# The recurrence stage's state update, moved from VectorE to ScalarE and TensorE

**Profiler page.** The page is one execution under the profiler, slowest core; times in us unless marked ns, Lnnn a source line. Parts: engine busy times, 40 slices in busy tenths (PEclk is TensorE's granted clock), DMA queues, the critical chain, the costliest instruction groups (busy, mean ns, idle before and its releaser), DMA issues. The chain is left out here.

```text
span 8121.9 us, 217686 instructions
## 1 busy us (share of the span) xinstructions
PE 7231.2 (89%) x74510; PEld 5288.9 (65%) x74510; DVE 6749.7 (83%) x8153; ACT 4754.7 (59%) x10889; POOL 5820.1 (72%) x3400
## 2 busy tenths in 40 slices
PE   8799999999999999999999999799999988888863
PEld 4577777777777777777777777444444435555542
DVE  7799999999999999999999999423232329999976
ACT  7778778778887787888877877211111113333320
POOL 1499999999999999999999999300000006777644
PEclk9999999999999999999999999899999998888875
DMA  6500000000000000000000000212211222222224
GB/s 208 157 1 16 16 8 8 16 13 4 16 16 0 16 16 0 16 16 0 17 16 0 16 5 0 81 74 92 88 72 72 93 77 88 88 85 86 86 84 155
DMA packets 198187, 389.94 MB, mean 48 GB/s; under 512 B 26224, under 2 KB 51888, under 8 KB 186544
## 3 DMA queue, kind: packets, MB, share of 16 engines
q1 hardware_dynamic: 189088, 370.45, 13.7%
q10 hardware_dynamic: 8976, 17.83, 0.6%
HBM read 208.52 MB, written 179.70 MB: 48 GB/s over the span
## 5 line engine op out<-in xcount | busy, mean ns | idle before, releaser
L494 POOL TENSOR_TENSOR scan_hc<-scan_h,scan_cb 128x1024 f32<-128x1024 f32 x2048 | 4776.3, 2367 | 103.0 <-PE scan_y L617 81.7
L659 DVE TENSOR_TENSOR_SCAN scan_h<-scan_a,scan_carry,scan_u 128x512 f32<-128x512 f32 x4096 | 4800.3, 1256 | 15.8 <-PE scan_u L606 8.0
L553 ACT ACTIVATE scan_a<-scan_dt,scan_aneg 128x512 f32<-128x512 f32 x4096 | 2658.3, 708 | 7.4 <-ACT scan_yo L533 7.4
L606 PE MATMUL scan_u<-scan_dg,scan_v 64*128 64x128 f32 x32768 | 2379.8, 285 | 313.3 <-DVE scan_h L659 269.5
L606 PEld LDWEIGHTS scan_u<-scan_dg,scan_v 64*128 64x128 f32 x32768 | 1990.4, 187 | 793.2 <-DVE scan_h L659 556.2
L617 PE MATMUL scan_y<-scan_ident,scan_hc 128*128 128x128 f32 x16408 | 2251.8, 280 | 14.3 <-ACT scan_yo L533 9.9
L617 PEld LDWEIGHTS scan_y<-scan_ident,scan_hc 128*128 128x128 f32 x16408 | 1758.2, 140 | 272.9 <-ACT scan_yo L533 15.7
L524 ACT ACTIVATE scan_dg<-scan_half,scan_bt 128x64 f32<-128x64 f32 x4096 | 1139.0, 341 | 5.9 <-DVE scan_onward L645 5.2
L164 POOL TENSOR_TENSOR mid_r<-mid_ve,mid_half_neg 128x4 f32<-128x4 f32 x32 | 32.4, 1012 | 1288.0 <-DVE mid_ve L132 797.7
L545 ACT ACTIVATE scan_carry<-scan_h,scan_onward 128x4 f32 (+1 forms) x1008 | 302.9, 300 | 934.3 <-DVE scan_h L659 934.2
L809 DVE TENSOR_TENSOR mid_x<-mid_x,mid_pa 128x512 f32<-128x512 f32 x64 | 44.1, 688 | 432.8 <-PE mid_pa L918 432.8
(11 more groups left out here) (212 smaller groups left out, 7246.5 us busy)
## 6 DMA issues: line engine op xcount, KB each, us to landing
scratch_y<-scan_yo ACTq DMA_DIRECT2D x17, 1024.0 KB, 4.3
pre_x<-in_x SPq DMA_DIRECT2D x16, 1024.0 KB, 5.7
scratch_dt<-pre_dt SPq DMA_DIRECT2D x16, 1024.0 KB, 5.8
scratch_vr<-pre_vr SPq DMA_DIRECT2D x16, 1024.0 KB, 4.7
scan_dt<-scratch_dt SPq DMA_DIRECT2D x16, 1024.0 KB, 5.3
scan_v<-scratch_vr SPq DMA_DIRECT2D x32, 512.0 KB, 7.6
mid_yr<-scratch_y SPq DMA_DIRECT2D x16, 1024.0 KB, 7.0
mid_x<-in_x SPq DMA_DIRECT2D x16, 1024.0 KB, 8.2
```

Source lines behind the costliest of these rows:

```text
L494: pool.tensor_tensor(hc[:, q].rearrange("p n (r j) -> p n r j", j=P), h[:, q].rearrange("p n (r j) -> p n r j", j=P), cb[:, bass.ds(b * NS ...
L553: ins = act.activation(a[:, q, n, :], dt[:, par, q, :], ACT.Exp, scale=aneg[:, q, bass.ds(m * 2 + n, 1)])
L606: mm = pe.matmul(u_ps[:, q % 2, g, k * HP:(k + 1) * HP, :], v[row, par, k, q, :], dg[row, buf, k], start=True, stop=True)
L659: ins = dve.tensor_tensor_scan(h[:, q, n, :], a[:, q, n, :], u_ps[:, q % 2, :, :, n].rearrange("p g t -> p (g t)"), carry[:, q, bass.ds(m ...
```

**Old kernel.**

| | before |
|---|---|
| time, median of 3 runs | 8120.26 us (8118.91 to 8121.44) |
| the profiled execution's own time | 8123.72 us |
| its span | 8121.9 us |
| VectorE busy over the span | 6749.7 us (83%) |
| TensorE matmuls busy | 7231.2 us (89%) |
| GpSimd busy | 5820.1 us (72%) |
| ScalarE busy | 4754.7 us (59%) |
| state update on VectorE, first and last start | 6716.7 and 7861.6 us |
| its instructions | 256, median 334 ns |

**Reference program.**

```python
def step(state, inp):                      # for each token t; 8 heads of 64
    k_t, v_t, w_t, r_t = inp
    kv = k_t[..., :, None] * v_t[..., None, :]
    state = (1.0 - w_t)[..., :, None] * state + kv
    out = jnp.einsum('bhd,bhde->bhe', r_t, state)
    return (state, out)
state0 = jnp.zeros((Bv, H, HS, HS), x.dtype)
state, outs = jax.lax.scan(step, state0, (kT, vT, wT, rT))
y = outs.transpose(1, 0, 2, 3).reshape(Bv, Tv, Cv) @ Wo.T
```

**Modification.** ScalarE scales the old state of the item's sequence by `total` into a new tile `sd`. TensorE multiplies `sd` by the identity into `su_ps`, with the first of the four products opening the bank, and the sums of keys times values are then added onto it. ScalarE copies the bank back to `s`. VectorE's four instructions are gone, and the waits that named them now name the ScalarE's counter `act_s`.

```diff
--- before.py
+++ after.py
@@ -1025,7 +1025,7 @@
         kz = sb("kz", [P, 2, C // 4, 3 * SUB])
 
         ats = sb("ats", [P, 2, Q, P]); k8t = sb("k8t", [P, Q, P])
-        ot = sb("ot", [P, Q, P]); s = sb("s", [P, 2, Q, P])
+        ot = sb("ot", [P, Q, P]); s = sb("s", [P, 2, Q, P]); sd = sb("sd", [P, Q, P])
         x3 = sb("x3", [P, D]); xo = sb("xo", [P, 2, D]); xf = sb("xf", [P, D]); sg = sb("sg", [P, D // 8, 9]); signs_of = sg[:, :, 0:8]; pr = sb("pr", [P, D])
         wo = sb("wo", [P, Q, D]); gam = sb("gam", [P, D]); bet = sb("bet", [P, D])
         NT = D // 8
@@ -1067,8 +1067,10 @@
 
         act_a = Count(sem("act_a"), 4)
 
-        after = Count(sem("after"), 17)
-        S_STATE, S_X3, S_VE, S_RT, S_XF, S_OH = 1, 2, 6, 11, 13, 17
+        after = Count(sem("after"), 16)
+        S_X3, S_VE, S_RT, S_XF, S_OH = 1, 5, 10, 12, 16
+
+        act_s = Count(sem("act_s"), 2)
 
         pool_b = Count(sem("pool_b"), 3)
 
@@ -1221,7 +1223,7 @@
             def totals(i, par, m):
                 totaled.begin(i)
 
-                after.wait(pool, i - 2, S_STATE)
+                act_s.wait(pool, i - 2, 1)
                 totaled.inc(join(LEVELS - 1, par))
 
             def flip(i, par, m):
@@ -1264,12 +1266,6 @@
             def state(i, par, m):
                 after.begin(i)
 
-                pe_b.wait(dve, i, B_STATE)
-                totaled.wait_all(dve, i)
-                for q in range(Q):
-                    last = dve.scalar_tensor_tensor(out=s[:, par, q, :], in0=s[:, par, q, :], scalar=total[:, par, q:q + 1], in1=su_ps[:, q, :], op0=ALU.mult, op1=ALU.add)
-                after.inc(last)
-
                 pe_b.wait_all(dve, i)
                 dve.wait_ge(ins_b[par], (m + 1) * 32)
                 act_r.wait(dve, i - 1, R_KEPT)
@@ -1351,6 +1347,7 @@
         @block.scalar
         def _(act):
             act_a.start(act)
+            act_s.start(act)
             act_r.start(act)
             moved.start(act)
             diagonal.start(act)
@@ -1386,6 +1383,21 @@
                 pe_b.wait(act, i, B_KEYS)
                 act_a.inc(act.copy(k8t[:], kt_ps))
 
+            def faded(i, par, m):
+                act_s.begin(i)
+
+                pe_b.wait(act, i - 1, B_STATE)
+                totaled.wait_all(act, i)
+                act_s.wait_all(act, i - 2)
+                for q in range(Q):
+                    last = act.activation(sd[:, q, :], s[:, par, q, :], ACT.Identity, scale=total[:, par, q:q + 1])
+                act_s.inc(last)
+
+            def new_state(i, par, m):
+
+                pe_b.wait(act, i, B_STATE)
+                act_s.inc(act.copy(s[:, par], su_ps[:]))
+
             def scores(i, par, m):
                 moved.begin(i)
 
@@ -1414,7 +1426,7 @@
             def outputs(i, par, m):
                 pe_b.wait(act, i, B_OUT)
                 act_a.inc(act.copy(ot[:], o_ps))
-            pipelined(act, ITEMS, [(4, own_reads), (3, pad_keys), (2, attended), (3, scores), (1, kept), (1, signs), (2, outputs)])
+            pipelined(act, ITEMS, [(4, own_reads), (3, pad_keys), (2, attended), (2, faded), (3, scores), (1, kept), (1, signs), (2, outputs), (2, new_state)])
 
         @block.tensor
         def _(pe):
@@ -1483,7 +1495,7 @@
             def reads(i, par, m):
 
                 pool_a.wait_all(pe, i)
-                after.wait(pe, i - 2, S_STATE)
+                act_s.wait_all(pe, i - 2)
                 act_a.wait(pe, i, 3)
                 for q in range(Q):
                     pe.matmul(o_ps[:, q, :], s[:, par, q, :], steps(ql[:, par, :, q * NI:(q + 1) * NI]), start=(q == 0), stop=True, skip_group_check=True)
@@ -1505,11 +1517,14 @@
             def sums(i, par, m):
 
                 act_a.wait(pe, i, 3)
-                after.wait(pe, i - 1, S_STATE)
+                act_s.wait_all(pe, i - 1)
+                act_s.wait(pe, i, 1)
+                for q in range(Q):
+                    pe.matmul(su_ps[:, q, :], ident[:], sd[:, q, :], start=(q == 0), stop=True, skip_group_check=True)
                 for q in range(Q):
                     for h2 in range(2):
                         cols = slice(h2 * E, (h2 + 1) * E)
-                        mm = pe.matmul(su_ps[cols, q, cols], k8t[:, q, cols], v[:, par, (2 * q + h2) * E:(2 * q + h2 + 1) * E], start=True, stop=True)
+                        mm = pe.matmul(su_ps[cols, q, cols], k8t[:, q, cols], v[:, par, (2 * q + h2) * E:(2 * q + h2 + 1) * E], start=False, stop=True, skip_group_check=True)
                 pe_b.inc(mm)
 
             def outputs(i, par, m):
```

**Effect.** New time over old: 0.9983, so close to no change.

The changed kernel takes 8104.68 us (median of 20 runs, 8096.79 to 8113.44) against 8119.12 us before (20 runs, 8112.90 to 8121.44): a ratio of 0.9983, 95% interval 0.9977 to 0.9990. It is faster by 14 us, where 47 were forecast. Its profiled execution took 8108.72 us, with a span of 8106.9 us.

The account below looks back on a forecast made before the run. VectorE was taken to set the pace, with GpSimd's key work limiting the saving to 0.73 us a turn. Saving 64 x 0.73 = 47 us, with added work off the path, gave 8120 - 47 = 8073 us, range 8052 to 8106.

Parts of the forecast that it names:

- VectorE sets the pace, and the update's 1.03 us come off its list: VectorE, busy 191.47 of 200 us, loses four state-update operations, 1.03 us a turn; counted alone, 64 items would save 66 us.
- GpSimd comes in at once, so that a turn gains only 0.73 us and closes at 17.45 us: GpSimd's power, awaited by VectorE's root correction, must wait for the keys: 0.73 us earlier, turn from 18.2 to about 17.45.
- Sixty-four turns save this alike: Over the whole stage, each of 64 items saves the same 0.73 us, 47 us in all.
- The added work stays off the path: ScalarE's instructions delay only copies and signs needed later; TensorE keeps about 1.7 us of wait; sums should not wait.
- Sizes of the added work: Per turn, ScalarE gets five instructions, 2.3 us; TensorE four 128x128 identity products, like four transposes spanning 0.66 us.
- The way to slower, ScalarE holding up TensorE beyond its room: ScalarE's 2.3 us delays copies, exceeding TensorE's 3.4 us room: turn grows about 0.6 us, 8160 us; chance of slower 0.05.

**Why the prediction was right about the ordinary turn and wrong in size.**

**Main cause of the measured outcome.** Taking the state update off VectorE did shorten the turn, by 0.77 us. But in 17 of 64 turns VectorE's centring (x minus its mean, times gamma, 128x512, in the normalization), waiting behind a product of GpSimd, was passed over while GpSimd went straight on to its next two products. It then took 3.80 us instead of 1.30 and made the turn 19.08 us long instead of 17.48, longer than the old 18.25. That gave back 27 us of 44 in the execution traced. Shown by one added wait on GpSimd, which leaves a gap of about 0.1 us between the first of these products and the next: the changed kernel with it had no such turn and took 8084.74 us, ratio 0.9955 (0.9938 to 0.9972) to the kernel before, against 0.9983 without it.

Point by point:

- *VectorE sets the pace, and the update's 1.03 us come off its list.* Right. With the update alone taken out, and nothing put in its place, an ordinary turn took 17.47 us, as in the changed kernel (17.48), against 18.25 before.
- *GpSimd comes in at once, so that a turn gains only 0.73 us and closes at 17.45 us.* Right where nothing else happened: undisturbed turns took 17.48 us. GpSimd's power (the inverse root of the variance, which VectorE's normalization waits for) now starts at 7210.87 us, when the product of the keys before it has just ended (7210.18 + 0.72 = 7210.90); before, GpSimd had waited 0.76 us there.
- *Sixty-four turns save this alike.* This step failed. The forecast multiplied one saving by 64 and had no term for VectorE's two 128x512 products of the normalization. That left them at their old durations (1.25 and 1.65 us), without a reason, although both contain waiting for GpSimd: with GpSimd quiet they take 0.75 us each. In 17 turns of the changed kernel they took 1.60 us more together, 27 us in all. From 6900 to 7700 us the first of them had a mean of 1.25 us before and 2.08 us after, the second 1.65 and 1.37 us. Two products that already wait for another engine are no fixed terms of a sum.
- *The added work stays off the path.* Right for the middle of the stage, missed at its ends, where VectorE's residual sum waits for TensorE: 2.29 and 3.00 us in the last two turns, where the kernel before waited 0.37 and 2.38. The first four and the last two intervals between residual sums together grew by 1.1 + 3.0 = 4.1 us, where the forecast took 4 us off them (6 x 0.73). With the update alone taken out the last two took 32.51 us, against 32.26 before: the saving, too, is lost there, to waits of 1.39 and 3.49 us for TensorE. The ends explain most of why even without a long turn the kernel took 8085 us and not 8073.
- *Sizes of the added work.* ScalarE's four scalings span 1.29 us and its copy 0.59, together 1.9 us, forecast 2.3. TensorE's four products span 1.06 us, forecast 0.66: they stand in the trace as eight matmuls, where the four transposes that they were likened to stood as four. TensorE's wait for VectorE fell from 3.4 to 1.8 us on average in an ordinary turn, forecast 1.7. Neither mattered.
- *The way to slower, ScalarE holding up TensorE beyond its room,* did not happen: from 6900 to 7700 us TensorE still waited for VectorE in every turn. The 0.6 us a turn at which it was priced had no working behind it.

The Trainium skill, in "SBUF — State Buffer", section "Who interferes with whom", says that a VectorE instruction with two inputs in SBUF contends with a GpSimd instruction that reads SBUF, that what they contend for is an exclusive lock, and that the order of issue decides which of them blocks. The ordinary turns agree that there is such a block: 1.30 us beside a product, 0.75 us without. By the starts in the trace they do not show the order: the centring waited for GpSimd's product whether its record began 0.03 us before it or 0.09 us after it. The long turns go further: there the wait lasted through three GpSimd instructions, 3.80 us, and what was measured decides. Had each wait ended with the one instruction that it began beside, every turn would have taken 17.48 us.

**Ruled out, and still open.** The added work of ScalarE and TensorE does not make the long turns: without it they were there, 7 in the execution traced. Nor does it matter whether the centring starts just before or just after GpSimd's product: started 0.09 us after it, 21 turns were long; started 0.02 us before it in the old kernel, with one VectorE piece moved, none. Nor is it the earlier hold-up of VectorE's 128x2 operation: with that gone 38 turns were long and the kernel took 8145.27 us. What went along with the long turns in all eight kernels traced is that GpSimd runs from its first product of keys to its last without a pause; a wait of 0.7 us, 0.18 us or 0.1 us on it, at one of two places (ahead of its power, or between the product that VectorE waits behind and the next), went along with none. The length is not all: a gap of 0.08 us behind GpSimd's very first copy of keys, further ahead in the turn, stands in all eight kernels, and four of them had long turns all the same. None of the 83 long turns in the four kernels that have any had a pause ahead of its power. That the pause itself does it, and not the slight shift of the two engines that comes with it, was not separated. Which turns of those left are long, and why 7 in one execution and 38 in another kernel, stays open.

**What to carry to other kernels.**

When two engines share a resource, the duration of an instruction in the trace may be mostly waiting: compare it with the same instruction where the other engine is quiet before moving it as a fixed block. A turn that becomes bimodal is seen in the distances between the starts of one instruction, not in means or busy shares; here VectorE was 96% busy before and after. Taking work off one engine also takes away the other's pauses, and where these were what let the first engine in, a deliberate short wait on the engine that has time can be worth more than the move itself (here one line on GpSimd was worth 23 us, and the whole move 14).

**What the runs showed of the hardware that was not expected.**

- A VectorE product of 128x512 with two inputs in SBUF took 0.75 us alone, 1.30 us when it waited for one GpSimd product and 3.80 us when it waited for three in a row. In a run without pauses GpSimd was sometimes let through three times before VectorE, which had been waiting since 0.02 us before the first of them.
- GpSimd pays as well: its 128x512 product took 1.73 us in the turns in which the engines alternated, 1.30 us when it was not interrupted.
- With a gap of 0.07 to 0.09 us between two of GpSimd's products VectorE came in at that place in every turn: of 64 centrings none took over 1.39 us.
- The number of such losses probably changes from execution to execution, though only one execution of each kernel was traced: 20 runs of the changed kernel spread over 16.7 us, those of the kernel before over 8.5 us.
